# Chunk states made at once, each chunk's attention in one row, and TensorE's loop unrolled, in a fused language-model tower

**Profiler page.** One profiled execution on the slowest core, in us unless ns is written; L12 is line 12 of the kernel. 1 busy time (PEld: TensorE's weight loads), 2 busy tenths in 40 slices (PEclk: granted clock), 3 DMA queues, 4 the chain that ended last, 5 costly groups with the idle time before them and its releaser, 6 DMA issues.

```text
span 418.2 us, 8927 instructions
## 1 busy us (share of the span) xinstructions
PE 394.1 (94%) x3296; PEld 342.3 (82%) x3296; DVE 284.9 (68%) x593; ACT 193.2 (46%) x386; POOL 87.0 (21%) x137
## 2 busy tenths in 40 slices
PE   3669999999999998999999999799999999999995
PEld 1368788987899887998899888798889988997894
DVE  3566878678748975279847886287855788367873
ACT  2136765644545454354446345363454544552230
POOL 5610040005300242003400053000430004000142
PEclk9959999999999999899999999899999999999999
DMA  5600010002010010100100010100101000100002
GB/s 192 200 1 2 2 53 2 2 0 54 2 53 1 6 50 3 52 2 18 37 26 26 2 53 2 53 2 2 52 2 52 2 2 0 52 2 2 0 2 100
DMA packets 8279, 12.13 MB, mean 29 GB/s; under 512 B 1050, under 2 KB 6960, under 8 KB 8240
## 3 DMA queue, kind: packets, MB, share of 16 engines
q1 hardware_dynamic: 6288, 5.94, 4.3%
q0 software_dynamic: 1536, 4.33, 3.6%
q10 hardware_dynamic: 416, 1.28, 0.9%
HBM read 7.36 MB, written 4.19 MB: 28 GB/s over the span
## 4 chain that ended last, share of the span: by engine, by line
PE 93%; DVE 2%; issue 2%; ACT 2%; DMA 1%; SPq 0%; ACTq 0%; DVEq 0%
PE ps L369 87%; PE ps L433 4%; PE ps L395 2%; ACT k_group L682 1%; DMA h<-in_ua_t 1%; DVE V L1000 1%; DVE y_lo L884 0%; ACT y_hi L682 0%; DVE h L865 0%; ACT L758 0%; DVE wqkv_lo L994 0%; PE ps L400 0%; SPq L259 0%; ACT h L682 0%; ACT round_hi L682 0%
## 5 line engine op out<-in xcount | busy, mean ns | idle before, releaser
L947 DVE TENSOR_TENSOR wts<-ps,cst 128x512 f32<-128x512 f32 x128 | 82.1, 683 | 6.8 <-PE ps L369 5.7
L369 PE MATMUL ps<-wqkv_hi,y_hi 128*128 128x352 f32 x192 | 69.2, 360 | 7.1 <-issue 4.6
L369 PE MATMUL ps<-wo_hi,at_hi 128*128 128x256 f32 x256 | 73.7, 288 | 0.0
L682 ACT ACTIVATE at_hi<-ps 128x512 fp32r<-128x512 f32 x64 | 38.3, 598 | 75.7 <-PE ps L369 75.6
L369 PE MATMUL ps<-wo_lo,at_hi 128*128 128x256 f32 x256 | 72.1, 282 | 0.0
L369 PE MATMUL ps<-wo_hi,at_lo 128*128 128x256 f32 x256 | 71.9, 281 | 0.0
L323 POOL TENSOR_TENSOR ln_ve<-ln_mv,cst 128x2 f32<-128x2 f32 (+1 forms) x33 | 6.4, 193 | 310.3 <-DVE ln_mv L877 282.8
L369 PE MATMUL ps<-wts,V 128*64 128x128 f32 x1024 | 70.0, 279 | 0.0
L369 PEld LDWEIGHTS ps<-wts,V 128*64 128x64 f32 x1024 | 54.6, 136 | 16.0 <-issue 11.3
L369 PE MATMUL ps<-wqkv_lo,y_hi 128*128 128x352 f32 x192 | 64.1, 334 | 0.0
L369 PE MATMUL ps<-wqkv_hi,y_lo 128*128 128x352 f32 x192 | 64.1, 334 | 0.0
(11 more groups left out here) (85 smaller groups left out, 619.6 us busy)
## 6 DMA issues: line engine op xcount, KB each, us to landing
out_h<-outb SPq DMA_DIRECT2D x7, 512.0 KB, 2.8
V<-in_wqkv ACTq DMA_DIRECT2D x1, 1056.0 KB, 5.3
outb<-in_wo SPq DMA_DIRECT2D x1, 1024.0 KB, 7.9
emb<-in_table,idx_cur POOLq DMA_INDIRECT x32, 2.9
raw_ff<-in_wff SPq DMA_DIRECT2D x1, 256.0 KB, 2.9
out_h<-outb SPq DMA_DIRECT2D x1, 256.0 KB, 2.1
out_h<-outb SPq DMA_DIRECT2D x2, 128.0 KB, 1.7
cst<-in_consts ACTq DMA_DIRECT2D x1, 198.5 KB, 2.5
```

The costliest lines, as they stand in the source:

```text
L369: return nc.tensor.matmul(*args, skip_group_check=True, **kw)
L682: return nc.scalar.activation(dst, src, ACT.Copy)
L947: tt(wts[:, c % 2, g * HG:(g + 1) * HG, :], ps[:, 5 + n % 2, :].rearrange("p (h t) -> p h t", t=P), causal.unsqueeze(1).to_broadcast([P, H ...
```

**Timings so far.**

| what | before |
|---|---|
| median time of three runs | 418.37 us |
| time of the profiled execution / its span | 420.03 us / 418.2 us |
| TensorE matmuls busy | 394.1 us (94%) |
| VectorE busy | 284.9 us (68%) |
| ScalarE busy | 193.2 us (46%) |
| chain that ended last, share of TensorE | 93% |
| attention matmuls (128x128, into 64 columns of the array) | 1024, mean 279 ns of one |
| QKV matmuls (128x352, low weights), mean of one | 334 ns |
| granted TensorE clock, mean | 0.978 |

**Computes.**

```python
def attention(query, W_Q, W_K, W_V, W_O):      # query: 8 x 512 x 256; 16 heads of 64
    q = jnp.tanh(einsum('btd,hdo->btho', query, W_Q)) * (PI / 4)
    k = jnp.tanh(einsum('btd,hdo->btho', query, W_K)) * (PI / 4)
    V = einsum('btd,hde->bthe', query, W_V)
    heads = cos(q) * cumsum(cos(k) * V, axis=1) + sin(q) * cumsum(sin(k) * V, axis=1)
    denom = cos(q) * cumsum(cos(k), axis=1) + sin(q) * cumsum(sin(k), axis=1) + EPS
    return einsum('deh,bthe->btd', W_O, heads / denom)
h = W[x] + lora(x)
h = h + attention(layernorm(h), ...)
h = h + layernorm(h) @ (W_ff + low_rank).T + bias
```

**Modification.** The three states of a batch are made in one go, right after the keys are turned, each chunk for itself; VectorE then masks them together and adds them up, and they are split and stored together. In each chunk the two cross products and all 16 heads run as one row on TensorE, and the four score products of the next chunk, the QKV products, transposes and feed-forward come between the rows. Scores of chunk 0 are all made ahead of the first row. The orders of ScalarE and VectorE follow: each splits both halves of the heads behind a row. TensorE's loop is written out for the eight batches; ScalarE and VectorE keep theirs. The batch sums of the keys move to another PSUM bank.

```diff
         low_ps = ps[:, 6, :]
...
 
                 if c > 0:
                     pe.wait_ge(s_atlo, done(b, 2 * C, 2 * c - 1 + half))
-                    if half == 0:
-                        pe.wait_ge(s_st, done(b, C - 1, c))
                     if (c, half) == (1, 0):
+                        pe.wait_ge(s_st, done(b, 1, 1))
                         pe.wait_ge(s_qgrp, done(b, 1, 1))
                     for i in range(2):
-                        last = mm(heads_ps[:, 4 * half + i:4 * half + 4:2, :], st[:, i * P:(i + 1) * P],
+                        last = mm(heads_ps[:, 4 * half + i:4 * half + 4:2, :], st[:, c - 1, i * P:(i + 1) * P],
                                   q_group[:, 2 * half:2 * half + 2, c * P:(c + 1) * P], start=(i == 0), stop=False)
                     if half == 1:
                         last.then_inc(s_cross, 1)
-                elif b.reg is not None or b.fixed > 0:
-                    pe.wait_ge(s_atlo, done(b + -1, 2 * C, 2 * C - 1 + half))
-
-            def state(b, c):
-
-                if c > 0:
-                    pe.wait_ge(s_stm, done(b, C - 1, c))
-                for g in range(G):
-                    last = mm(state_ps[32 * g:32 * (g + 1), :], k_rep[:, c, 32 * g:32 * (g + 1)],
-                              V[:, c, g * HG * E:(g + 1) * HG * E], start=(c == 0), stop=True,
-                              tile_position=(0, 32 * g))
+                else:
+                    pe.wait_ge(s_stm, done(b, 1, 1))
+                    if half == 0 and b.fixed > 0:
+                        pe.wait_ge(s_atlo, done(b + -1, 2 * C, 2 * C))
+
+            def states(b):
+
+                if b.fixed == 0:
+                    pe.wait_ge(s_vev, C + 2 * (C - 1))
+                else:
+                    pe.wait_ge(s_atlo, done(b + -1, 2 * C, 2 * C))
+                for c in range(C - 1):
+                    for g in range(G):
+                        last = mm(state_ps[32 * g:32 * (g + 1), c, :], k_rep[:, c, 32 * g:32 * (g + 1)],
+                                  V[:, c, g * HG * E:(g + 1) * HG * E], start=True, stop=True,
+                                  tile_position=(0, 32 * g))
                 last.then_inc(s_stmm, 1)
 
...
-            def between(b, c, g, first, last):
+            def fill(b, c, i, first, last):
 
                 prev, nxt = b + -1, b + 1
-                if not last and (c, g) == (0, 1):
-                    do_turn_y(0, nxt, 0)
-                if not first:
-                    if (c, g) == (2, 2):
+                if last:
+                    if (c, i) == (0, 0):
                         do_turn_y(1, prev, 0)
-                    if (c, g) == (3, 1):
+                    if (c, i) == (0, 1):
                         do_turn_y(1, prev, 1)
-                    if (c, g) == (3, 3):
+                    if (c, i) == (0, 3):
                         do_ffn(prev, 0)
-                if not last and (c, g) in AHEAD:
-                    qkv(nxt, AHEAD.index((c, g)))
-                if not last and (c, g) == (1, 2):
-                    do_turn_y(0, nxt, 1)
-                if last and c > 0 and g % 2 == 1:
-                    half = 2 * (c - 1) + g // 2
-                    out_proj(b, half * PAIRS // 2, (half + 1) * PAIRS // 2)
-                if not first and (c, g) == (3, 3):
-                    do_ffn(prev, 1)
+                    if c > 0 and i in (1, 3):
+                        half = 2 * (c - 1) + i // 2
+                        out_proj(b, half * PAIRS // 2, (half + 1) * PAIRS // 2)
+                    if (c, i) == (1, 3):
+                        do_ffn(prev, 1)
+                    return
+                if c < C - 1 and i > 0:
+                    if (c, i) == (0, 2):
+                        do_turn_y(0, nxt, 1)
+                    if (c, i) == (2, 2) and not first:
+                        do_turn_y(1, prev, 1)
+                    qkv(nxt, 3 * c + i - 1)
+                if not first:
+                    if (c, i) == (1, 3):
+                        do_turn_y(1, prev, 0)
+                    if (c, i) == (2, 3):
+                        do_ffn(prev, 0)
+                    if (c, i) == (3, 3):
+                        do_ffn(prev, 1)
 
...
                 step(0)
                 k_sums(b)
                 turn_k(b)
+                if not first:
+                    states(b)
...
                 weights(b, 0, 0)
                 weights(b, 0, 1)
                 step(5)
+                if first:
+                    states(b)
+                weights(b, 0, 2)
+                step(6)
+                weights(b, 0, 3)
+                step(7)
+                if not last:
+                    do_turn_y(0, nxt, 0)
                 for c in range(C):
-                    cross(b, c, 0)
                     for half in range(2):
-                        for i in range(2):
-                            if half == 0:
-                                weights(b, c, 2 + i)
-                            elif c < C - 1:
-                                weights(b, c + 1, i)
-                        if c == 0:
-                            step(6 + half)
-                        between(b, c, 2 * half, first, last)
-                        for g in (2 * half, 2 * half + 1):
-                            attend(b, c, g)
-                        if half == 0:
-                            if c < C - 1:
-                                state(b, c)
-                            cross(b, c, 1)
-                        between(b, c, 2 * half + 1, first, last)
+                        cross(b, c, half)
+                    for g in range(G):
+                        attend(b, c, g)
+                    for i in range(G):
+                        if c < C - 1:
+                            weights(b, c + 1, i)
+                        fill(b, c, i, first, last)
                 if not last:
                     misc_read.clear()
-            iterations(pe, run)
+
+            for n in range(BATCHES):
+                run(Batch(n), n == 0, n == BATCHES - 1)
...
+            def sum_states(b):
+
+                dve.wait_ge(s_stmm, done(b, 1, 1))
+                tt(st_mask[:, :, :].rearrange("p c (h e) -> p c h e", e=E),
+                   state_ps.rearrange("p c (h e) -> p c h e", e=E),
+                   cst[:, C_HEAD:C_HEAD + HG].unsqueeze(1).unsqueeze(3).to_broadcast([P, C - 1, HG, E]),
+                   ALU.mult).then_inc(s_stm, 1)
+                dve.wait_ge(s_stm, done(b, 1, 1))
+                tt(st_mask[:, 1, :], st_mask[:, 1, :], st_mask[:, 0, :], ALU.add).then_inc(s_stsum1, 1)
+                dve.wait_ge(s_stsum1, done(b, 1, 1))
+                tt(st_mask[:, 2, :], st_mask[:, 2, :], st_mask[:, 1, :], ALU.add).then_inc(s_stsum, 1)
+
+            def states_to_stack(b, first):
+                if not first:
+                    dve.wait_ge(s_cross, done(b + -1, C - 1, C - 1))
+                dve.wait_ge(s_sthi, done(b, 1, 1))
+                stack(st[:, :, :], st_hi[:, :, :], st_mask[:, :, :], lo_k).then_inc(s_st, 1)
...
                 k_to_mix(b, first)
+                if not first:
+                    sum_states(b)
                 if not last:
                     add_lora(nxt, 0)
                 q_to_mix(b, first)
                 q_heads(b)
                 if first:
                     centre_ff()
-                stats(0, 0)
+                else:
+                    states_to_stack(b, first)
                 mask(b, 0, 0)
                 mask(b, 0, 1)
+                if not first:
+                    add_attention(prev, 0)
                 if not last:
                     add_lora(nxt, 1)
+                stats(0, 0)
+                mask(b, 0, 2)
+                mask(b, 0, 3)
+                stats(0, 1)
+                if first:
+                    sum_states(b)
+                lo(0, 0)
+                if first:
+                    states_to_stack(b, first)
+                if not first:
+                    add_attention(prev, 1)
                 for c in range(C):
-                    mask(b, c, 2)
-                    mask(b, c, 3)
-                    if c < C - 1:
-                        mask_state(b, c)
                     heads_lo(b, c, 0)
                     if c < C - 1:
-                        state_to_stack(b, c)
+                        mask(b, c + 1, 0)
...
+                    if c == 3:
                         if first:
-                            weight_lo(3, wo_lo, raw_wo, wo_hi, slice(PAIRS // 2, PAIRS)).then_inc(s_wdone, 1)
-                    if c == 3 and not first:
-                        if last:
-                            add_attention(b, 1)
-                            norm_stats(1, h2, (s_h2, done(b, 2, 2)), b, 1)
-                        add_ffn(prev, 1)
+                            weight_lo(4, wff_lo, raw_ff, wff_hi, slice(0, KD)).then_inc(s_wdone, 1)
+                        else:
+                            add_ffn(prev, 0)
+                            add_ffn(prev, 1)
```

(164 more changed lines are left out.)

**After the run.** Slower: a run takes 2.8% more time than it did.

The changed kernel takes 429.48 us, the median of four runs, against 418.19 us of the kernel before beside it; the ratio is 1.0283 with a 95% interval from 1.0236 to 1.0329. The profiled execution took 430.22 us and has a span of 428.4 us, 10.2 us more than before.

A forecast was written before the change was run, and what follows sets the result against it. TensorE was taken to bound the kernel, through its work, gaps and clock. The terms 418.4 - 8 - 16 + 25 + 7 + 3 were given as about 427, lowered to 425 us; 8 times in 10 between 411 and 434.

The forecast's parts named there:

- The cause of the loss: Second feed-forward pair behind the last row, sharing the first pair's bank: TensorE waits in six batches, 6 x 4.2 = 25 us.
- The chain of the gap: From the last row's end: ScalarE copy 0.60, VectorE subtraction 0.68, read-out 0.88, with hand-overs about 2.45 us of idle TensorE.
- The clock behind the gap: Behind the wait at each of six batch ends: same lowered-clock penalty as behind the loop's jump, 1.75 us each.
- Unrolling: TensorE's loop written out: two jumps go, each with 2.45 us idle and about 1.75 us lowered clock; about 8 us saved.
- Rows and states: Attention matmuls in every batch: halving eight blocks and merging three state groups saves an estimated 2 us a batch, 16 in all.
- Small waits in the middle batches: VectorE's longer queue ahead of the first masks makes TensorE wait perhaps 1 to 1.5 us more each; 7 us in the sum.
- The two ends: First and last batch: the last loses fills, about 3 us; the first was counted in the saving of 2 us a batch.
- The strongest way to the other side: Middle batches: clock does not fall behind the 2.45 us gap and small waits vanish, leaving about 411 us; no separate chance given.

**Why the prediction was right, and where its sum was not.**

**The cause of the loss.** The forecast was slower, 425 us, for one main reason: the second feed-forward pair stands directly behind a batch's last attention row and shares a PSUM bank with the first, whose read-out VectorE does only behind both splits of that row. That is what happened. In the changed kernel TensorE waits for this read-out six times, 13.2 us in all, and in three of these places the clock falls to half behind the wait, about 1.5 us each, together some 17.7 us. With that one VectorE step moved ahead of the row the kernel took 413.34 us instead of 429.48, less than the 417.13 of the kernel before, measured beside it.

**The chain of the gap.** Forecast from a ScalarE copy of 0.60 us, a subtraction of 0.68 and a read-out of 0.88 as 2.45 us; it measured 2.20 us. The hand-overs were set a quarter of a microsecond too long.

**The clock behind the gap.** The forecast took the penalty of the loop's jump, 1.75 us, for all six gaps, 10.5 us. It came behind three, 4.5 us in all: stretches of 3.6 us behind gaps of the same 2.2 us show a granted clock of 0.54 and 0.55 in two cases, 0.70 in one and 1.00 in three. The mechanism was there and the term was more than twice too large: it was priced from one execution, in which the clock fell behind both jumps.

**Unrolling.** Forecast at 8 us from the batches of 51.08 and 50.77 us beside others of 46.87. Unrolling alone took the kernel before from 417.13 to 411.13 us, and the batch that held a jump then took 46.88 us. The traces' 8.1 us agree with the forecast; the medians give 6.0 us. The 8 us were read from a profiled execution of 420.03 us, 1.7 above its median, with a clock of 0.54 and 0.68 behind the two jumps. That this fall is not certain was seen where the loop was put back into the kernel with the early read-out: there the jumps left TensorE idle for 2.46 and 2.62 us, and the clock behind both was 1.00.

**Rows and states.** Forecast at 2 us in each of eight batches, 16 us. In the six middle batches, once the gap is out of the way, a batch takes 45.12 us instead of 46.87, so 1.75 us each and 10.5 in all. The mechanism and the size per batch were right; the mistake was to count the first and last batch too, which lost time. How the 1.75 us divide between the rows and the merged states no run shows.

**Small waits in the middle batches.** The step that failed outright: VectorE's longer queue ahead of the first masks was to cost 1 to 1.5 us more a batch, 7 us. With the read-out moved, TensorE is busy 45.12 of 45.12 us in a middle batch. The term was a guess and not added up from rows. In the changed kernel VectorE is through with the masks of the first row just in time:

```profile
...
192.07 1.26 DVE L961 TENSOR_TENSOR wts<-ps,cst 128x512 f32<-128x512 f32 x2
...
193.38 1.97 PE L368 MATMUL ps<-wts,V 128*64 128x128 f32 x32
...
```

The masks end at 193.33 and the row begins at 193.38, with no wait recorded; with the read-out moved the two times are 187.38 and 187.44. How much more the queue could take was not tried.

**The two ends.** The last batch was forecast to lose 3 us and lost 6.7 against before; the first was forecast to gain as the others and lost 3.9. TensorE's waits in the changed first batch that the kernel before does not have are 2.2 us for a V eviction on ScalarE, 1.7 us for the masked states and 1.4 us for masks: the states wait for values of V that, in the first batch alone, are made just ahead of them. In the last batch there is no following batch whose products could fill the room between rows, and the fills that are left depend on each other: TensorE is idle 4.2 us more there than before, and its mean clock is 0.94 instead of 0.99. These causes are read from the traces. One queue there was tried: with a ScalarE copy of the last batch moved behind the next row the kernel took 428.65 us, within the spread of the whole change, and the last stretch was 0.8 us shorter, so it was a small part of the 6.7.

That the number came so near is in part luck, for the errors cancel. The terms of the forecast, 418.4 - 8 - 16 + 25 + 7 + 3, give 429.4 and not the 427 that stood there, a slip in the adding. By the traces they measured: unrolling -8.1, rows in the middle batches -10.5, gaps and clock +17.7, small waits none, the two ends +3.9 and +6.7 (what their own rows won included), together +9.7 where the spans differ by 10.2. The gaps with their clock and the small waits were thus set 14 us too high, and the rows and the two ends 13 us too favourable. The strongest way to the other side, no fall of the clock and no small waits, came about half; it was not enough because the ends cost more.

**What to carry to other kernels.**

When work between matmul blocks is regrouped into longer rows, look at every bank that two fills share: its reader has a place in another engine's order of work, and what stands ahead of it there decides whether the second fill can start. Put the read-out ahead of the work that depends on the next row, not behind it. And judge a reordering by its first and last turn as well as by its middle: here 10.5 us won in six middle batches were lost again at the two ends, so that the row order without gaps and with the loop as before took 420.67 us against 417.13.

**What the runs showed of the hardware beyond what was expected.**

Gaps of one length did not have one effect on the clock. Of six gaps of 2.2 us in the changed kernel, alike in what TensorE did before and after, three left the granted clock at 1.00 and three were followed by matmuls at 1.2 GHz. With a ScalarE copy moved in the last batch alone, two of the same six gaps were (0.63 and 0.53 over the 3.6 us behind them). Both jumps of the loop were in the kernel before (2.45 and 2.11 us idle; 0.54 and 0.68), and neither with the loop put back into the kernel with the early read-out (2.46 and 2.62 us; 1.00 and 1.00). That is 7 of 16.

Nor did the fall come at one time. In the changed kernel TensorE ran at 2.4 GHz up to 122.97 us behind a gap that ended at 121.57, and only then were 352-column matmuls 0.29 us apart instead of 0.16. Behind the gap that ended at 170.52 the fall came within 0.3 us, and behind the one that ended at 314.28 the first matmul was slow already (0.58 us instead of 0.39).

Even two runs of nearly the same program differ: in the first batch the stretch from 45.70 to 53.50 us ran at 1.00 in the changed kernel and at 0.78 with the read-out moved, though that move touches nothing there. A gap of this length is therefore priced as its own length for certain, and 1.5 to 1.8 us more somewhat less than every second time.
